# The tower's loop over pairs of pairs: fourteen bodies written out in place of an engine loop

## What was changed

The engine loop becomes a Python loop, so that the fourteen bodies are laid out one behind another in each engine's instructions, with the pair numbers as constants. The order of the steps, the waits and the barriers are the same.

```diff
             body(TURNS["first"], ((0, 1), (0,)), (None, None), (2, 1), 0)
-            with nc.Fori(0, PAIRS // 2 - 2) as i:
+            for i in range(PAIRS // 2 - 2):
                 body(TURNS["loop"], both, (2 * i, 2 * i + 1), (2 * i + 4, 2 * i + 3), i + 1)
             body(TURNS["loop"], both, (PAIRS - 4, PAIRS - 3), (None, PAIRS - 1), BODIES - 1)
```

## The computation

```python
x = _patch_embed(images, conv_w, conv_b, cls_token, pos_emb)
x = _block(x, ln1_0, qkv_0, wo_0, ln2_0, gate_0, up_0, down_0)
x = _block(x, ln1_1, qkv_1, wo_1, ln2_1, gate_1, up_1, down_1)
x = rmsnorm(x, ln_f)
...                                  # retention block on x
logits = x_normed @ Wg               # top 2 of 8 experts; each row is sent to its experts' slots
```

## The kernel as it stood

| | before |
|---|---|
| median of 3 runs | 5414.32 us |
| lowest and highest | 5408.1 and 5417.1 us |
| profiled execution, its time | 5409.32 us |
| profiled execution, span | 5407.4 us |
| mean granted TensorE clock | 0.819 of full speed |
| busy: PE, DVE, POOL, ACT | 4453.5, 3015.4, 1864.1, 1765.2 us |
| code fetched (queues q8 and q14) | 5.32 and 1.27 MB |

### Profiler output for the unedited kernel

The page is one execution under the profiler, slowest core; times in us unless marked ns, Lnnn a source line. Parts: engine busy times, 40 slices in busy tenths (PEclk is TensorE's granted clock), DMA queues, the critical chain, the costliest instruction groups (busy, mean ns, idle before and its releaser), DMA issues. The chain is left out here.

```text
span 5407.4 us, 97745 instructions
## 1 busy us (share of the span) xinstructions
PE 4453.5 (82%) x38160; PEld 2967.4 (55%) x38160; DVE 3015.4 (56%) x8402; ACT 1765.2 (33%) x3774; POOL 1864.1 (34%) x1952
## 2 busy tenths in 40 slices
PE   4798888888798888889888888988769968885892
PEld 2454555555455544555455455555469956664782
DVE  2455555545555555555555555555434468885677
ACT  1222232223222222323222232332135556663441
POOL 1122222222322222222222222222145558886573
PEclk8778787877877787777878778787789988997996
DMA  6223121413312131422212142230035532221665
GB/s 137 35 62 75 28 72 28 93 21 79 76 29 73 28 80 26 87 60 43 75 28 74 26 93 55 48 78 7 4 127 166 166 115 84 79 65 51 207 198 193
DMA packets 248158, 414.80 MB, mean 77 GB/s; under 512 B 39852, under 2 KB 147262, under 8 KB 247678
## 3 DMA queue, kind: packets, MB, share of 16 engines
q1 hardware_dynamic: 191294, 337.91, 26.0%
q0 software_dynamic: 39168, 56.80, 3.4%
q10 hardware_dynamic: 17216, 13.49, 0.8%
HBM read 216.74 MB, written 191.24 MB: 75 GB/s over the span
## 5 line engine op out<-in xcount | busy, mean ns | idle before, releaser
L777 ACT ACTIVATE shared<-ps 99x396 f32<-99x396 f32 (+1 forms) x1472 | 662.1, 500 | 1501.1 <-PE ps L616 863.7
L1071 POOL TENSOR_TENSOR rs<-eps,neg_half 99x4 f32<-99x4 f32 (+1 forms) x224 | 371.7, 1660 | 1868.2 <-DVE eps L874 1867.2
L1228 POOL DMA_INDIRECT done_rows<-m_o,m_to_row x456 | 446.9, 980 | 308.9 <-DVE m_o L1400 189.0
L934 DVE TENSOR_REDUCE mp<-ps 99x4 f32<-99x788 f32 x512 | 468.9, 972 | 126.7 <-PE ps L616 125.3
L1285 PEld LDWEIGHTS ps<-m_wt,m_g 128*128 128x128 f32 x2736 | 370.6, 191 | 46.1 <-DVE m_g L1392 9.3
L1285 PE MATMUL ps<-m_wt,m_g 128*128 128x128 f32 x2736 | 378.6, 275 | 1.2 <-DVE m_g L1392 0.6
L616 PE MATMUL ps<-kst,qst 64*99 64x198 f32 x2048 | 256.3, 369 | 144.2 <-DVE mp L934 95.6
L659 PE MATMUL ps<-shared,vp 99*32 99x198 f32 (+1 forms) x4096 | 348.9, 421 | 17.8 <-ACT shared L777 17.8
L1010 DVE TENSOR_TENSOR shared<-ps,w_decay 99x396 f32<-99x396 f32 (+1 forms) x512 | 211.1, 462 | 253.8 <-PE ps L748 253.3
L304 POOL DMA_INDIRECT slot_rows<-xn_row,slot x256 | 255.5, 998 | 217.2 <-DVE slot L298 147.3
L616 PE MATMUL ps<-qst,kst 64*99 64x198 f32 x2048 | 317.3, 350 | 14.4 <-ACT shared L777 10.1
(11 more groups left out here) (271 smaller groups left out, 9099.7 us busy)
## 6 DMA issues: line engine op xcount, KB each, us to landing
slot_rows<-blank SPq DMA_DIRECT2D x256, 412.5 KB
img<-x_dram SPq DMA_DIRECT2D x192, 196.0 KB
img<-x_dram SPq DMA_DIRECT2D x192, 189.0 KB
m_wt<-WM_dram SPq DMA_DIRECT2D x57, 578.0 KB
m_xrow<-slot_rows SPq DMA_DIRECT2D x114, 264.0 KB, 3.7
m_wt<-WM_dram SPq DMA_DIRECT2D x57, 450.0 KB, 3.3
b_back<-done_rows SPq DMA_DIRECT2D x64, 198.0 KB
c_back<-done_rows SPq DMA_DIRECT2D x64, 198.0 KB
```

The lines of the kernel that those rows point to most:

```text
L777: act.activation(dst, src, func, bias=bias, scale=scale).then_inc(done, 1)
L934: dve.tensor_reduce(m, ps[0:C, at:at + 2, 0:2 * TP].rearrange("p n (h t) -> p n h t", h=2)[:, :, :, 0:T], AX.X, ALU.max, negate=True).then ...
L1071: pool.tensor_tensor(lane.rs[:, 0:4 * groups], lane.eps[:, 0:4 * groups], neg_half[:, 0:4 * groups], ALU.pow).then_inc(lane.rsqrt, 1)
L1228: pool.indirect_dma_start(done_rows, bass.IndirectOffsetOnAxis(ap=to_row[:, j, c:c + 1], axis=0), o[:, j % OUT_RING, c, :], None)\
```

## Measured

Run time stayed within half a per cent, down by 0.47%.

| | before | written out |
|---|---|---|
| median | 5402.08 us (13 executions, 5390.33 to 5423.3) | 5383.07 us (13 executions, 5371.38 to 5396.02) |
| profiled execution, its time | 5409.32 us | 5381.91 us |
| span | 5407.4 us | 5380.0 us |
| mean granted TensorE clock, profiled execution | 0.819 | 0.815 |

The ratio is 0.9953, with a 95% interval from 0.9936 to 0.997. Another 48 executions of the kernel before, taken beside the experiments, have a mean of 5406.0 us, and the 13 of the table 5405.1 us; the mean of the 13 written out is 5384.1 us.

The account below looks back on a forecast made before the run. Bodies were taken as bound by TensorE and the chain handing work between it and other engines, with a barrier stop between bodies. Thirteen times 3.6 us, 47 us, gave 5368 us, range 5338 to 5398 us.

Parts of the forecast that it names:

- The stop at the boundary: Between looped bodies, TensorE's uncovered 3.78 us branch: 3.3 us a boundary would go, 3.6 to 3.9 us with first matmuls.
- The sum: Over the loop's 13 taken branches: thirteen times 3.6 us, 47 us gained.
- the give-back inside the bodies: Inside the looped bodies: the gain may be lost again, leaving only 4 us and a time of 5410 us.
- how the bodies' inner waits fall: Waits inside the bodies: an allowance of 10 us or so each way.
- The warning in the first body: First looped body, no branch ahead: 238.1 us against 238.4 us for the others, by which only 4 us would come.
- the direct count: At the boundaries: 3.6 us saved at each of thirteen, 47 us, taken over the comparison of body lengths.
- Register work on SyncE: On SyncE's loads, which don't set the pace: its removal counts as nothing.
- Stalls by code fetching on VectorE and ScalarE: In each body, one 3.8 us stall per engine: 106 us less the 47, 5473 us; slower had 0.06.

## Review

### Why the prediction was half right: the stop went, and half of it came back in the bodies

The kernel with the fourteen bodies written out gained 21.9 us, where 46 us were forecast.

**The stop at the boundary: right.** The prediction said that in 13 of 14 passes TensorE's branch took 3.78 us with nothing to cover it, and that 3.3 us a boundary would go, 3.6 us with the slower first matmuls behind it. TensorE had started 4.93 us after VectorE's last instruction; written out it starts 1.48 us after it, within 0.02 us in every body, and the first eight matmuls took 0.94 us in place of 1.66. Over the 14 bodies of a profiled execution the starts came 44.5 us earlier in all. The Trainium skill, "Runtime: NRT & Kernel Launch", section "Instruction fetch mechanics", says that prefetch is sequential and that a taken branch to a target outside the engine's small window of code stalls for a fetch. The trace agrees: TensorE's taken branch took 3.78 us in the median, its untaken one 0.08 us. VectorE's branch took 0.07 us in the median, and those of ScalarE and GpSimd 0.05 us.

**The sum: this step failed.** "Thirteen times 3.6 us is 47 us; this is the sum" put the give-back inside the bodies at nothing, and left "10 us or so each way for how the bodies' inner waits fall". The means of the executions moved by 21.9 us (5406.0 to 5384.1 us). The main cause of that gap is TensorE's clock: at 0.8204 on average in 48 executions before and 0.8142 in 13 after, the time at its lower level rose from 1942 to 2000 us, and at 0.356 us lost for each us of it this is 20.6 us. A line through the lengths of 70 bodies of five kernels gives that price, and 0.94 for each us by which a body starts earlier: 44.5 us of earlier starts, at 0.94, less 20.6 us, is 21.2 us. The 0.94 is the less sure of the two, 0.76 when one of the five kernels is left out, which would give 13 us; the clock's 21 us hardly change. That the stop itself is worth half its length or less, and not that straight code costs something, was shown by putting a stop of the same average length, in which TensorE waits for GpSimd, into the written-out kernel: it cost 11 us, with a standard error of 5, when its length varied from body to body, and 19 us, with one of 10, when it didn't, where 13 stops add 43 us. A delay by matmuls instead of a stop, 87 us in all, cost 40 us.

**How the give-back works, as far as shown.** The same short wait inside a body can end with a fall of the clock or without one. In a written-out body TensorE waited 2.37 us for VectorE and then spent 10.3 us at 0.53 of its clock; in one whose start a stop had put off by 3.3 us, the same wait of 2.37 us brought no fall, the clock stayed at 1.00 over the same 10.3 us of the body, and both bodies ended after 232.1 us. That fall, 15 to 25 us behind VectorE's last instruction, is missing in 7 of the 13 bodies with a fixed stop and in 2 of 13 in the loop, but in none of the 13 with stops that varied, so it isn't the whole of the give-back. The moment at which a body's waits come seems to count as well as their length. With later starts the bodies had on average less time at the lower clock (99 us in the written-out kernel's profiled execution, 92 to 97 us in the four others with full matmuls). Why starts later by 3 to 6 us on average all came out on that side isn't settled; no run moved the start by small, equal steps. The Trainium skill, "TensorE: Matmul & The Clock Gate", Part 1, section "What's actually happening", says that the lower clock is the default and that activity releases it. By that alone, less idle time should have meant less time at the lower clock. The runs show 58 us more, so the measurement decides here.

**The warning in the first body: read and set aside.** The prediction saw that the first looped body, with no branch ahead, had lasted 238.1 us against 238.4 us for the others, that by this only 4 us would come, and took the direct count instead. Neither single body was a price. With its code and its boundary unchanged, the body written out in both kernels took 232.1 us before and 237.6 us after. What came back is 1.6 us a body (20.6 over 13), less than that spread, and the first body, no shorter for want of a stop, was a sign of it.

**The side terms.** Register work on SyncE was counted as nothing, and nothing shows of it. Stalls by code fetching on VectorE and ScalarE, the way to 5473 us, didn't come: 6.16 MB were fetched in all, 6.59 MB before, and the written-out code with the stops put back took 5403.4 and 5395.4 us in the mean, no more than the loop's 5406.0 us. The kernel before had been measured at 5414 us in three executions and is 5404 us in the median of 48. So the forecast time of 5368 us and the measured 5383 us stand 15 us apart, while the gains, 46 and 22 us, stand 24 us apart; that the time came nearer than the gain is luck with the three executions that it started from.

### What to carry to other kernels

Here an engine loop with 1926 matmuls in its body cost 3.8 us a pass on TensorE, the engine with the most instructions, and under 0.1 us on the others. Writing it out removed that, where a barrier left nothing to cover it, and fetched no more code. No run had a smaller body. In a kernel in which TensorE's clock goes up and down many times a body, price a few us of delay or gain at a quarter to a half, as the four kernels here measured it, until bodies at both levels have been compared, and never from one body: take the spread of equal bodies first. When an experiment puts back a delay in such a kernel, vary it from pass to pass: the fixed one scattered over 90 us, the varied one over 46 us.

### What the runs showed that was not expected

- Equal bodies come in a few lengths, not in a cloud, mostly 230.7, 232.1, 234.1, 238.9 and 240.4 us in the written-out kernel. With a fixed stop the times spread more as well, from 5356 us in the shortest execution to 5446 us in the longest, where the written-out kernel spans 25 us. That the one comes from the other isn't shown.
- With score and value matmuls cut from 198 to 36 columns the kernels gained only 18 us with the loop and 12 us written out (medians of 5387.1 and 5373.1 us), while the clock sank from about 0.82 to 0.79. The score matmuls `ps<-qst,kst` took 307 ns in the mean, 355 ns at full width. The first row is of the written-out kernel with full matmuls, the second of the cut one, both from the groups of TensorE:

```profile
L616 PE MATMUL ps<-qst,kst 64*99 64x198 f32 x2048 | 320.6, 355 | 14.0 <-ACT shared L777 10.1 <-DVE qst L926 1.8
```

```profile
L617 PE MATMUL ps<-qst,kst 64*99 64x36 f32 x2048 | 305.3, 307 | 30.6 <-ACT shared L779 25.7 <-DVE qst L930 1.8
```
